# Writing only the padding rows that can still be needed: fills of a routing buffer replaced by eight fills at counted places

## The chip, the core and the metric

The kernel runs on one core of one Trainium2 chip. The metric is device time in microseconds (us) from start to end of the launch. The engines are TensorE (PE; its weight loads are shown apart as PEld), VectorE (DVE), ScalarE (ACT), GpSimd (POOL) and SyncE (SP), which here only issues DMAs. They meet through semaphores alone; each runs its own instructions in program order.

## What is computed

2048 tokens of 256 features pass one layer: layer norm, attention over a 64-row context with 16 heads, residual; then a second layer norm, a shared expert for every token and two of eight experts per token, chosen by a router, residual again.

```
x = x + tanh(g_xattn) * attention(layernorm(x), ctx)
y = layernorm(x)
scores = sigmoid(y @ W_gate_router);  sel = top_k(scores + expert_bias, 2)
w = scores[sel] / sum(scores[sel])
shared = (silu(y @ Wg_s) * (y @ Wu_s)) @ Wd_s
routed = sum over the two e in sel of  w_e * (silu(y @ Wg[e]) * (y @ Wu[e])) @ Wd[e]
x = x + tanh(g_ffn) * (shared + routed)
```

## The kernel before

**Tiles and stages.** The tokens are 16 tiles of 128 rows (T = 16). Weights are folded first. Then a software pipeline, `token_loop`, runs steps t = -3 to 15. In step t the engines do attention for tile t, the second norm of tile t-1 (`second_norm` on DVE, POOL and ACT), the shared expert's first half for tile t-2, and the scores of tile t+2. A short stretch with the last routing work and the second half of the shared expert follows. Then `expert_loop` runs 39 expert tiles of 128 rows, and the results are gathered and added.

**The order in one step.** POOL does the small arithmetic of the second norm (four instructions beginning at L575; they wait for DVE's `mv`, L1000), the multiply of the probabilities by `row_inv` (L595, waits for DVE's reciprocal at L1028), and the low half of one expert's weights (L601 in steps 2 to 9, L608 in steps 10 to 13; waits for ACT's high half). ACT then writes the normalized tile `xn2` (L689), PE transposes it (L1277), ACT copies the transpose (L695) and DVE subtracts (L983). PE then runs `attention(t)`, and DVE adds its result (L994) and takes the statistics (L997, L1000), which opens the next step. All these stand in program order on their engines.

**Routing.** Tiles are routed in batches (`BATCHES`). For a batch that ends before tile z, DVE chooses the experts in step z+1 (`choose`, L899 to L921), PE computes ranks in step z+2 (`rank`, L1265 to L1270) and DVE turns them into row numbers (`place`, L930 to L938, which also adds the batch's counts to `carry`). With them POOL scatters the rows of one tile, each twice (once per chosen expert), into `rows_dram` by two indirect DMAs (`put_rows`, L561). `rows_dram` has one area of REGION = 16 tiles per expert, filled from its start. The expert stage works on whole tiles of 128 rows, so the rows behind an expert's last token must hold padding: `pad_rows`, with a marker that sends their result nowhere. One more tile, `PAD_TILE`, is all padding.

**The fills.** SP writes padding over the areas ahead of the scatters: `fill_first` covers the first six tiles of each area (eight DMAs, L398), `fill_next(s)` the next tile of all eight areas (ten DMAs, L404), between the loads of the expert weights. A scatter of tile t waits for the fill that covers the rows it can reach (`filled`).

**The end of routing.** After the token loop POOL still scatters tiles 12 to 15. SP waits for all scatters and for the table `tile_src` (L958), loads addresses into registers and issues the gathers of the first four expert tiles (L473); PE transposes the first (L1371). In `second_norm` ACT waits, before it overwrites a slot of `xn2`, for the scatters of the tile that was in it eight tiles earlier (KEEP = 8).

Of the kernel before, what the change touches and what calls it, by code (L numbers as in the profile page):

```python
# [7 lines left out]
I32 = mybir.dt.int32  # L8
# [38 lines left out]
def flamingo_layer(nc, x, ctx_kv, g_xattn, g_ffn, Wq, bq, Wk, bk, Wv, bv, Wo, bo,  # L47
# [15 lines left out]
    with stack:  # L63
# [94 lines left out]
        tile_row = sb("tile_row", [1, Q + RING], I32)  # L158
        low_turns = sb("low_turns", [1, RING], I32)
# [78 lines left out]
        count_ps_done = sem("count_ps_done")  # L238
        pad_ready = sem("pad_ready")
        rows_put = [sem(f"rows_put{r}") for r in range(KEEP)]  # L240
        pads_put = sem("pads_put")
        filled = [sem(f"filled{s}") for s in range(REGION - FIRST + 1)]
# [149 lines left out]
        def fill_first(eng):  # L392

            eng.wait_ge(pad_ready, 3)
            eng.dma_start(rows_dram[PAD_TILE * P:(PAD_TILE + 1) * P, :], pad_rows[:, :]).then_inc(pads_put, 16)
            for e in range(E):
                area = rows_dram[e * REGION * P:(e * REGION + FIRST) * P, :]
                eng.dma_start(area.rearrange("(p r) d -> p r d", r=FIRST),  # L398
                              pad_rows[:, :].unsqueeze(1).to_broadcast([P, FIRST, ROW])).then_inc(filled[0], 16)

        def fill_next(eng, s):

            areas = rows_dram[0:PAD_TILE * P, :].rearrange("(e s p) d -> s p e d", s=REGION, p=P)
            eng.dma_start(areas[FIRST - 1 + s], pad_rows[:, :].unsqueeze(1).to_broadcast([P, E, ROW])).then_inc(filled[s], 16)  # L404

# [4 lines left out]
        def _(sp):  # L410
# [22 lines left out]
            fill_first(sp)  # L433
# [4 lines left out]
            for e in range(E):  # L438
                q = e % 2
                after(sp, w_lo_done, e - 1)  # L440
                for half, W in enumerate((Wg, Wu)):
                    sp.dma_start(raw_w[q][:, :, half * F:(half + 1) * F],
                                 W[e:e + 1, :, :].rearrange("o (k p) f -> p (o k) f", p=P)).then_inc(raw_loaded[q], 16)
                if e >= 2:
                    fill_next(sp, e - 1)
            for n in range(4):
# [8 lines left out]
                fill_next(sp, E - 1 + n)  # L455
# [6 lines left out]
            sp.wait_ge(pads_put, 16)  # L462
# [32 lines left out]
        def _(pool):  # L495
# [57 lines left out]
            def put_rows(t):  # L553

                if t == 0:
                    pool.wait_ge(filled[0], 16 * E)
                if t >= FIRST:
                    pool.wait_ge(filled[t - FIRST + 1], 16)
# [5 lines left out]
            def put_tile(t):  # L564

                b = [t < z for _, z in BATCHES].index(True)
                pool.wait_ge(slot_done, b + 1)
                pool.wait_ge(payload_done, b + 1)
                put_rows(t)
# [12 lines left out]
            def step(t, q):  # L582
# [27 lines left out]
                if t == T - 2:  # L610
                    put_tile(9)
# [3 lines left out]
            for t in range(BATCHES[4][0], T):  # L615
                put_tile(t)
# [190 lines left out]
        def _(dve):  # L807
# [115 lines left out]

            def place(b, last=False):
# [77 lines left out]
            def step(t, q):  # L1002
# [26 lines left out]
                if t == -1:  # L1029
                    B_low(range(HP // 2, HP))  # L1030
                if inside(v):
                    hidden(v)
# [13 lines left out]
                for b, (_, z) in enumerate(BATCHES):  # L1046
                    if z + 2 == t:
                        place(b)
# [98 lines left out]
        def _(pe):  # L1147
# [143 lines left out]
            def step(t, q):  # L1291
# [10 lines left out]
                if inside(t):  # L1302
                    pe.wait_ge(norm_done, t + 1)
                    for h in range(2):
# [4 lines left out]
                        mm.then_inc(pT_done, 1)  # L1309
                if inside(v):  # L1310
                    shared_up(v, q)
# [11 lines left out]
                for b, (_, z) in enumerate(BATCHES):  # L1323
                    if z + 2 == t:
                        rank(b)
# [103 lines left out]
```

## Time and profile before

| | |
|---|---|
| time, median of 3 runs | 318.01 us (317.27 to 321.83) |
| the profiled execution | 318.01 us, its span 316.2 us |
| busy share PE / PEld / DVE / ACT / POOL | 87 / 78 / 79 / 48 / 51 % |
| DMA traffic | 49.73 MB, mean 157 GB/s |
| chain that ended last | PE 64%, DVE 20%, issue 6%, DMA 3% |

The span is the time from the first to the last instruction of the core; the profiled execution's own time is 1.8 us longer. Busy shares are averages over stages with different limits, so what one stage is limited by is read from its own rows. "The chain that ended last" is followed back from the last instruction to what released it, step by step.

### The profile page before, as it was taken

What the parts mean: (1) busy time and instruction counts of PE and PEld (TensorE: products, weight loads), DVE (VectorE), ACT (ScalarE), POOL (GpSimd) and SP (SyncE); (2) the same over time, 40 slices, a digit from 0 to 9 for tenths busy, and PEclk for the clock granted to TensorE, in tenths of its full rate; (3) what the DMA queues carried; (4) which work ended last, traced back from release to release, by engine and by line L of the source; (5) the groups of instructions that cost most, each with busy time, mean ns of one, the idle gap of its engine ahead of it and who ended that gap; (6) DMA issues with size and microseconds to landing.
All of it is one profiled execution on the core that took longest, in us unless ns stands there. A gap on an engine that the chain in (4) does not pass through costs nothing.

```text
span 316.2 us, 6379 instructions
## 1 busy us (share of the span) xinstructions
PE 275.7 (87%) x1721; PEld 248.2 (78%) x1722; DVE 249.4 (79%) x707; ACT 152.4 (48%) x387; POOL 159.8 (51%) x208
## 2 busy tenths in 40 slices
PE   2886997999989989989996779898899999999680
PEld 1876686899979979978995758696899999999460
DVE  0786889899999999899998574579776777777766
ACT  1182273556556556554653326554455555555210
POOL 7020222355536868878886775319434344444400
PEclk9997999999999999999998998999999999999877
DMA  6799994006655574767710122223343334444578
GB/s 179 254 356 326 289 293 124 0 1 188 185 187 163 177 228 131 228 212 228 229 39 32 55 85 84 87 68 103 100 127 109 103 111 125 119 121 150 162 256 275
DMA packets 45052, 49.73 MB, mean 157 GB/s; under 512 B 3976, under 2 KB 41698, under 8 KB 45026
## 3 DMA queue, kind: packets, MB, share of 16 engines
q1 hardware_dynamic: 39442, 38.85, 41.5%
q0 software_dynamic: 3408, 8.46, 7.9%
q10 hardware_dynamic: 2176, 2.10, 2.0%
q8 instruction: 13, 0.21, 0.3%
q14 instruction: 13, 0.11, 0.1%
HBM read 21.67 MB, written 28.64 MB: 159 GB/s over the span
## 4 chain that ended last, share of the span: by engine, by line
PE 64%; DVE 20%; issue 6%; DMA 3%; POOL 2%; SPq 2%; ACT 2%; another core or an unknown queue 0%; DVEq 0%; POOLq 0%; ACTq 0%
PE scores_ps L1216 7%; PE bank L1216 6%; PE scores_ps L1218 6%; PE scores_ps L1217 6%; PE bank L1218 6%; PE bank L1217 6%; PE scores_ps L1249 3%; DMA x_sb<-in_x_dram 3%; PE bank L1371 3%; PE bank L1202 2%; DVE probs L1043 2%; PE bank L1307 2%; PE bank L1249 2%; DVE row_max L1037 2%; PE bank L1161 2%
## 5 line engine op out<-in xcount | busy, mean ns | idle before, releaser
L630 POOL DMA_INDIRECT routed_dram<-probs,sct_idx x39 | 38.2, 979 | 55.4 <-ACT probs L796 52.3
L595 POOL TENSOR_TENSOR probs<-probs,row_inv 128x1024 f32<-128x1024 f32 x16 | 30.6, 1911 | 28.4 <-DVE row_inv L1028 28.2
L561 POOL DMA_INDIRECT rows_dram<-xn,slot_i x32 | 32.0, 1000 | 15.1 <-issue 11.7
L1216 PE MATMUL bank<-AB_hi,pT_hi 128*128 128x256 f32 x128 | 37.8, 295 | 0.0
L1218 PE MATMUL bank<-AB_hi,pT_lo 128*128 128x256 f32 x128 | 36.5, 285 | 0.0
L1217 PE MATMUL bank<-AB_lo,pT_hi 128*128 128x256 f32 x128 | 36.4, 285 | 0.0
L1216 PE MATMUL scores_ps<-AB_hi,xnT_hi 128*128 128x512 f32 x64 | 26.1, 407 | 7.4 <-DVE xnT_lo L1008 7.4
L711 ACT ACTIVATE probs<-probs 128x1024 f32<-128x1024 f32 x16 | 16.9, 1059 | 18.6 <-DVE probs L1043 18.6
L1217 PE MATMUL scores_ps<-AB_lo,xnT_hi 128*128 128x512 f32 x64 | 25.3, 395 | 0.0
L1218 PE MATMUL scores_ps<-AB_hi,xnT_lo 128*128 128x512 f32 x64 | 25.3, 395 | 0.0
L1216 PEld LDWEIGHTS bank<-AB_hi,pT_hi 128*128 128x128 f32 x128 | 24.9, 194 | 0.0
L1217 PEld LDWEIGHTS bank<-AB_lo,pT_hi 128*128 128x128 f32 x128 | 24.9, 194 | 0.0
L1218 PEld LDWEIGHTS bank<-AB_hi,pT_lo 128*128 128x128 f32 x128 | 24.8, 194 | 0.0
L1019 DVE TENSOR_TENSOR pT_lo<-bank,pT_hi 128x512 fp32r<-128x512 f32 x32 | 20.5, 683 | 1.2 <-ACT pT_hi L731 0.8
L1037 DVE TENSOR_REDUCE row_max<-scores_ps 128x16 f32<-128x1024 f32 x16 | 19.5, 1221 | 2.4 <-PE scores_ps L1218 1.2
L1216 PEld LDWEIGHTS scores_ps<-AB_hi,xnT_hi 128*128 128x128 f32 x64 | 12.0, 188 | 11.3 <-DVE xnT_lo L1008 9.1
L1104 DVE TENSOR_TENSOR xnT_lo<-bank,xnT_hi 128x256 fp32r<-128x256 f32 x39 | 16.6, 425 | 4.2 <-ACT xnT_hi L781 3.1
L1043 DVE TENSOR_TENSOR probs<-scores_ps,row_max 128x1024 f32<-128x1024 f32 x16 | 19.5, 1216 | 0.1
L1024 DVE TENSOR_REDUCE row_sum<-probs 128x16 f32<-128x1024 f32 x16 | 19.4, 1209 | 0.2 <-ACT probs L711 0.2
L731 ACT ACTIVATE pT_hi<-bank 128x512 fp32r<-128x512 f32 x32 | 17.2, 594 | 4.6 <-PE bank L1307 4.4
L695 ACT ACTIVATE xn2T_hi<-bank 128x256 fp32r<-128x256 f32 x16 | 6.2, 385 | 26.0 <-PE bank L1277 24.2
L1307 PE MATMUL bank<-ident,probs 128*128 128x128 f32 x128 | 16.7, 273 | 0.0
(223 smaller groups left out, 864.2 us busy)
## 6 DMA issues: line engine op xcount, KB each, us to landing
rows_dram<-pad_rows SPq DMA_DIRECT2D x10, 1040.0 KB, 6.8
rows_dram<-pad_rows SPq DMA_DIRECT2D x8, 780.0 KB, 12.5
probs<-rows_dram SPq DMA_DIRECT2D x30, 130.0 KB
x_sb<-in_x_dram SPq DMA_DIRECT2D x2, 1024.0 KB, 10.1
AB_free<-routed_dram SPq DMA_DIRECT2D x4, 512.0 KB, 3.8
AB_free<-routed_dram SPq DMA_DIRECT2D x8, 256.0 KB, 5.4
out_dram<-x_sb ACTq DMA_DIRECT2D x8, 256.0 KB, 2.3
raw_buf<-in_L_ffn_Wg_dram SPq DMA_DIRECT2D x8, 192.0 KB, 2.5
```

Source lines behind the costliest of these rows:

```text
L561: nc.gpsimd.indirect_dma_start(rows_dram[:, :], bass.IndirectOffsetOnAxis(ap=slot_i[:, t, k:k + 1], axis=0), xn2[:, t % KEEP, :], None).th ...
L595: nc.gpsimd.tensor_tensor(pr, pr, row_inv[:, :].unsqueeze(2).to_broadcast([P, H, KV]), ALU.mult).then_inc(norm_done, 1)
L630: nc.gpsimd.indirect_dma_start(routed_dram[:, :], bass.IndirectOffsetOnAxis(ap=sct_idx[(k - 2) % (2 * RING)][:, 0:1], axis=0), y_sb[ks][:, ...
L731: nc.scalar.activation(pT_hi[:, 4 * h:4 * h + 4, :], pT_ps[h][:, :].rearrange("p (c s) -> p c s", c=4), ACT.Copy).then_inc(pT_hi_done, 1)
L1019: nc.vector.tensor_tensor(pT_lo[:, 4 * h:4 * h + 4, :], pT_ps[h][:, :].rearrange("p (c s) -> p c s", c=4), pT_hi[:, 4 * h:4 * h + 4, :].bi ...
L1024: nc.vector.tensor_reduce(row_sum[:, :], prob[1 - q][:, :].rearrange("p (h k) -> p h k", k=KV), AX_X, ALU.add).then_inc(sum_done, 1)
L1037: nc.vector.tensor_reduce(row_max[:, :], sc, AX_X, ALU.max).then_inc(max_done, 1)
L1043: nc.vector.tensor_tensor(prob[q][:, :].rearrange("p (h k) -> p h k", k=KV), sc, row_max[:, :].unsqueeze(2).to_broadcast([P, H, KV]), ALU. ...
L1216: nc.tensor.matmul(out_ap, a_hi, b_hi, start=first, stop=False)
L1217: nc.tensor.matmul(out_ap, a_hi, b_lo, start=False, stop=False)
L1218: return nc.tensor.matmul(out_ap, a_lo, b_hi, start=False, stop=last)
L1307: mm = nc.tensor.transpose(pT_ps[h][:, c * P:(c + 1) * P], prob[q][:, (4 * h + c) * P:(4 * h + c + 1) * P], ident[:, :])
```

## The change

The fills ahead of the scatters are gone. Instead, once tiles 0 to 11 are routed, PE sums the counts of all tiles so far (`count` on batch 3) into `count_ps`, which then holds the first row in each area that no routed token has taken. DVE copies it to `pad_row` (`pad_rows_at`), SP loads the eight numbers into registers and writes PAD_ROWS = 5 tiles of padding from that row on in each area: eight DMAs of 640 rows, 5.3 MB, in place of 18 DMAs with 17 MB. (8 x 6 x 128 and 10 x 8 x 128 rows of 1040 bytes are 17.0 MB; 8 x 640 rows are 5.3 MB.) Rows of tiles 0 to 11 are scattered without waiting for any fill. The rows of tiles 12 to 15 go over padding, so POOL waits for all pads (`pads_put`) before their eight DMAs. REGION grows by one tile.

Four more things move. The batches become (0,4), (4,7), (7,10), (10,12), then as before. In a step, PE's `rank` stands behind the transposes of the probabilities and ahead of the shared expert, where it stood behind the scores; DVE's `place` stands behind the reciprocal, where it stood behind the subtraction of the maxima. POOL's scatters stand at the end of a step, behind multiply and low halves, where they stood between norm and multiply. And they are dealt to steps otherwise: tile 0 in step 6, 1 in 7, 2 and 3 in 8, 4 in 9, 5 and 6 in 10, none in 11, 7 and 8 in 12, 9 in 13, 10 in 14, 11 in 15.

```diff
-REGION = T
+REGION = T + 1
-BATCHES = [(0, 3), (3, 6), (6, 9), (9, 12), (12, 14), (14, 15), (15, 16)]
-FIRST = 6
+BATCHES = [(0, 4), (4, 7), (7, 10), (10, 12), (12, 14), (14, 15), (15, 16)]
+COUNTED = 3
+PAD_ROWS = T - BATCHES[COUNTED][1] + 1
...
+        def put_pads(eng):
+
+            regs = [eng.alloc_register(f"pad{r}") for r in range(E)]
+            eng.wait_ge(pad_row_done, 1)
+            eng.load(regs, pad_row[0:1, :])
+            for r in regs:
+                at = eng.snap(r, min_val=0, max_val=(PAD_TILE - PAD_ROWS) * P)
+                eng.dma_start(rows_dram[bass.ds(at, PAD_ROWS * P), :].rearrange("(p r) d -> p r d", r=PAD_ROWS),
+                              pad_rows[:, :].unsqueeze(1).to_broadcast([P, PAD_ROWS, ROW])).then_inc(pads_put, 16)
...
-            fill_first(sp)
...
-                if e >= 2:
-                    fill_next(sp, e - 1)
+            sp.wait_ge(pad_ready, 3)
+            sp.dma_start(rows_dram[PAD_TILE * P:(PAD_TILE + 1) * P, :], pad_rows[:, :]).then_inc(pads_put, 16)
...
-                fill_next(sp, E - 1 + n)
+
+            put_pads(sp)
...
-            sp.wait_ge(pads_put, 16)
+            sp.wait_ge(pads_put, 16 * (E + 1))
...
-                if 6 <= t < T - 1:
-                    put_tile(t - 6)
-                if t == T - 1:
-                    put_tile(10)
-                    put_tile(11)
...
-                if t == T - 2:
-                    put_tile(9)
+                if t == 6:
+                    put_batch(0, slice(0, 1))
...
+                if t == 10:
+                    put_batch(1, slice(1, 3))
+                if t == 12:
+                    put_batch(2, slice(0, 2))
...
             second_norm(T - 1)
-            for t in range(BATCHES[4][0], T):
-                put_tile(t)
+            pool.wait_ge(pads_put, 16 * (E + 1))
+            put_batch(4)
+            put_batch(5)
+            put_batch(6)
...
+            def pad_rows_at():
+
+                dve.wait_ge(pads_ps_done, 1)
+                nc.vector.tensor_copy(pad_row[:, :], count_ps[0:1, :]).then_inc(pad_row_done, 1)
```

GpSimd in step 12 of the kernel before: `mv` is the statistics, `AB_lo` the low half of Wd, the DMA with `slot_i` a scatter.

```order
L575 TENSOR_TENSOR ve<-mv,eps_col 128x1 [waits xn2_done,mv2_done]
L576 TENSOR_TENSOR neg_mean<-mv,minus_one 128x1
L578 TENSOR_TENSOR rstd<-ve,minus_half 128x1 [waits ln2_step]
L580 TENSOR_TENSOR shift<-neg_mean,rstd 128x1 [waits ln2_step]
L561 DMA rows_dram<-xn,slot_i 16512x260 [waits filled1,xn2_done,payload_done,slot_done]
L561 DMA rows_dram<-xn,slot_i 16512x260 [waits xn2_done]
L595 TENSOR_TENSOR probs<-probs,row_inv 128x1024 [waits inv_done]
L608 TENSOR_TENSOR AB_lo<-raw_buf,AB_hi 128x1024 [waits wd_hi_done]
```

The same step of the changed kernel, and the norm of step 13 behind it.

```order
L570 TENSOR_TENSOR ve<-mv,eps_col 128x1 [waits xn2_done,mv2_done]
L571 TENSOR_TENSOR neg_mean<-mv,minus_one 128x1
L573 TENSOR_TENSOR rstd<-ve,minus_half 128x1 [waits ln2_step]
L575 TENSOR_TENSOR shift<-neg_mean,rstd 128x1 [waits ln2_step]
L585 TENSOR_TENSOR probs<-probs,row_inv 128x1024 [waits inv_done]
L598 TENSOR_TENSOR AB_lo<-raw_buf,AB_hi 128x1024 [waits wd_hi_done]
L556 DMA rows_dram<-xn,slot_i 17536x260 [waits xn2_done,payload_done,slot_done]
L556 DMA rows_dram<-xn,slot_i 17536x260 [waits xn2_done] x3
L570 TENSOR_TENSOR ve<-mv,eps_col 128x1 [waits xn2_done,mv2_done]
```

One tile's scatters stood ahead of the multiply; now two tiles' stand behind the low half, directly ahead of the next step's norm. Step 10 reads the same.

GpSimd behind the last step of the token loop, before: the scatters of tiles 12 to 15 follow the last norm.

```order
L580 TENSOR_TENSOR shift<-neg_mean,rstd 128x1 [waits ln2_step]
L561 DMA rows_dram<-xn,slot_i 16512x260 [waits filled7,xn2_done,payload_done,slot_done]
L561 DMA rows_dram<-xn,slot_i 16512x260 [waits xn2_done]
L561 DMA rows_dram<-xn,slot_i 16512x260 [waits filled8,xn2_done,payload_done,slot_done]
L561 DMA rows_dram<-xn,slot_i 16512x260 [waits xn2_done]
```

And in the changed kernel.

```order
L575 TENSOR_TENSOR shift<-neg_mean,rstd 128x1 [waits ln2_step]
L556 DMA rows_dram<-xn,slot_i 17536x260 [waits payload_done,xn2_done,slot_done,pads_put]
L556 DMA rows_dram<-xn,slot_i 17536x260 [waits xn2_done] x3
L556 DMA rows_dram<-xn,slot_i 17536x260 [waits xn2_done,payload_done,slot_done]
L556 DMA rows_dram<-xn,slot_i 17536x260 [waits xn2_done]
```

The eight scatters are the same; the first of them now waits for every pad DMA.

## Rows read from the trace of the kernel before

**Rows 1.** The page: its head, the pad fills of the steps, one weight load.
```profile
span 316.2 us, 6379 instructions
...
rows_dram<-pad_rows SPq DMA_DIRECT2D x10, 1040.0 KB, 6.8
...
raw_buf<-in_L_ffn_Wg_dram SPq DMA_DIRECT2D x8, 192.0 KB, 2.5
```
**Rows 2.** Busy time by stretch; after it granted clock, DMA share, GB/s.
```profile
25.00:30.00 5.00, 4.41 (x27) 4.41 (x28) 2.64 (x8) 1.47 (x2) 0.00 (x0) 0.66 1.10 350
30.00:35.00 5.00, 3.99 (x23) 3.16 (x22) 4.49 (x17) 0.87 (x2) 2.32 (x4) 1.00 1.08 294
...
40.00:45.00 5.00, 5.00 (x24) 4.31 (x24) 4.55 (x8) 4.74 (x9) 1.24 (x1) 1.00 1.11 302
```
**Rows 3.** GpSimd in step 12: start us, us, line, operation, [idle before].
```profile
150.67 0.19 POOL L575 TENSOR_TENSOR ve<-mv,eps_col 128x1 f32<-128x1 f32 x1
...
152.41 1.06 POOL L561 DMA_INDIRECT rows_dram<-xn,slot_i  x1 [0.62 <-issue]
...
154.76 1.91 POOL L595 TENSOR_TENSOR probs<-probs,row_inv 128x1024 f32<-128x1024 f32 x1
156.63 2.40 POOL L608 TENSOR_TENSOR AB_lo<-raw_buf,AB_hi 128x1024 fp32r<-128x1024 f32 x1
```
**Rows 4.** GpSimd in step 2, which has no scatter, and the next norm.
```profile
64.50 0.19 POOL L575 TENSOR_TENSOR ve<-mv,eps_col 128x1 f32<-128x1 f32 x1 [2.25 <-DVE mv L1000]
...
67.65 1.90 POOL L595 TENSOR_TENSOR probs<-probs,row_inv 128x1024 f32<-128x1024 f32 x1 [2.05 <-DVE row_inv L1028]
...
72.49 0.19 POOL L575 TENSOR_TENSOR ve<-mv,eps_col 128x1 f32<-128x1 f32 x1 [0.95 <-DVE mv L1000]
```
**Rows 5.** VectorE in steps 12 and 13.
```profile
150.25 0.18 DVE L1000 BATCH_NORM_AGGREGATE mv<-stats 128x2 f32<-128x6 f32 x1
...
153.10 0.25 DVE L1028 RECIPROCAL row_inv<-row_sum 128x16 f32<-128x16 f32 x1
...
155.38 0.41 DVE L983 TENSOR_TENSOR xn2T_lo<-bank,xn2T_hi 128x256 fp32r<-128x256 f32 x1
...
158.19 0.18 DVE L1000 BATCH_NORM_AGGREGATE mv<-stats 128x2 f32<-128x6 f32 x1
```
**Rows 6.** TensorE and ScalarE in step 12.
```profile
154.04 0.38 PE L1277 MATMUL bank<-ident,xn 128*128 128x128 f32 x2
...
154.74 1.05 ACT L755 ACTIVATE AB_hi<-raw_buf 128x1024 fp32r<-128x1024 f32 x1
```
**Rows 7.** A step with expert choice, busy time by engine.
```profile
132.00:142.00 10.00, 9.28 (x62) 8.37 (x60) 9.45 (x32) 6.92 (x17) 7.46 (x9) 1.00 0.65 194
```
**Rows 8.** GpSimd, the norm in step 15.
```profile
177.54 0.20 POOL L575 TENSOR_TENSOR ve<-mv,eps_col 128x1 f32<-128x1 f32 x1
```
**Rows 9.** Who waits for that norm: TensorE, then VectorE.
```profile
179.44 0.44 PE L1277 MATMUL bank<-ident,xn 128*128 128x128 f32 x2 [1.69 <-ACT xn L689]
...
180.33 0.43 DVE L983 TENSOR_TENSOR xn2T_lo<-bank,xn2T_hi 128x256 fp32r<-128x256 f32 x1 [1.37 <-ACT xn2T_hi L695]
```
**Rows 10.** VectorE in step 14.
```profile
168.81 0.18 DVE L1000 BATCH_NORM_AGGREGATE mv<-stats 128x2 f32<-128x6 f32 x1
...
171.33 0.25 DVE L1028 RECIPROCAL row_inv<-row_sum 128x16 f32<-128x16 f32 x1
```
**Rows 11.** The last two row scatters, first gather, first expert transposes.
```profile
195.67 0.96 POOL L561 DMA_INDIRECT rows_dram<-xn,slot_i  x1 [2.11 <-DVE slot_i L933]
196.94 0.96 POOL L561 DMA_INDIRECT rows_dram<-xn,slot_i  x1 [0.31 <-issue]
...
201.35 1.53 SPq L473 DMA_DIRECT2D probs<-rows_dram  x3
...
203.74 0.41 PE L1371 MATMUL bank<-ident,probs 128*128 128x128 f32 x2 [0.67 <-ACT AB_free L760]
```
**Rows 12.** A stretch at the lower clock.
```profile
171.00:175.00 4.00, 4.00 (x22) 4.00 (x23) 2.02 (x9) 0.39 (x1) 3.67 (x3) 0.61 0.20 71
```

More of the change, by code:

```diff
@@ L158, in flamingo_layer @@
         tile_row = sb("tile_row", [1, Q + RING], I32)
+        pad_row = sb("pad_row", [1, E], I32)
         low_turns = sb("low_turns", [1, RING], I32)
@@ L238, in flamingo_layer @@
         count_ps_done = sem("count_ps_done")
+        pads_ps_done = sem("pads_ps_done")
+        pad_row_done = sem("pad_row_done")
         pad_ready = sem("pad_ready")
@@ L241, in flamingo_layer @@
         pads_put = sem("pads_put")
-        filled = [sem(f"filled{s}") for s in range(REGION - FIRST + 1)]
         tile_row_done = sem("tile_row_done")
@@ L562, in put_rows, with put_batch @@
                                                  xn2[:, t % KEEP, :], None).then_inc(rows_put[t % KEEP], 16)
-            def put_tile(t):
-                b = [t < z for _, z in BATCHES].index(True)
+            def put_batch(b, part=slice(None)):
                 pool.wait_ge(slot_done, b + 1)
                 pool.wait_ge(payload_done, b + 1)
-                put_rows(t)
+                for t in list(range(*BATCHES[b]))[part]:
+                    put_rows(t)
             def second_norm(w):
@@ L609, in step @@
                                             Wd_hi[:, part, :].bitcast(F32), ALU.subtract).then_inc(wd_lo_done, 1)
-                if t == T - 2:
-                    put_tile(9)
+                if t == 6:
+                    put_batch(0, slice(0, 1))
+                if t == 7:
+                    put_batch(0, slice(1, 2))
+                if t == 8:
+                    put_batch(0, slice(2, 4))
+                if t == 9:
+                    put_batch(1, slice(0, 1))
+                if t == 10:
+                    put_batch(1, slice(1, 3))
+                if t == 12:
+                    put_batch(2, slice(0, 2))
+                if t == 13:
+                    put_batch(2, slice(2, 3))
+                if t == 14:
+                    put_batch(3, slice(0, 1))
+                if t == 15:
+                    put_batch(3, slice(1, 2))
             token_loop(step, between)
             second_norm(T - 1)
-            for t in range(BATCHES[4][0], T):
-                put_tile(t)
+            pool.wait_ge(pads_put, 16 * (E + 1))
+            put_batch(4)
+            put_batch(5)
+            put_batch(6)
             def late_add(z):
@@ L1030, in step @@
                     B_low(range(HP // 2, HP))
+                for b, (_, z) in enumerate(BATCHES):
+                    if z + 2 == t:
+                        if b == COUNTED:
+                            pad_rows_at()
+                        place(b)
                 if inside(v):
@@ L1309, in step @@
                         mm.then_inc(pT_done, 1)
+                for b, (_, z) in enumerate(BATCHES):
+                    if z + 2 == t:
+                        rank(b)
+                        if b == COUNTED:
+                            count(range(*BATCHES[b]), pads_ps_done)
                 if inside(v):
@@ L1322, in step @@
                     mm.then_inc(scores_done, 1)
-                for b, (_, z) in enumerate(BATCHES):
-                    if z + 2 == t:
-                        rank(b)
                 if inside(w):
```

16 lines of the change are left out of this document (removed).

## The prediction, made before the changed kernel was run

> **What bounds the kernel now.** I read the page first, then the chain of waits, and then the timelines of the stages that the change touches: the steps with scatters (6 to 15) and the stretch from step 14 to the first expert tile. The profiled execution took 318.01 us, the median of the runs shown, with a span of 316.2 us [rows 1]; 1.8 us lie around it, and I add them to the span I forecast.
>
> In the token loop a plain step takes 7.9 us, from one `mv` on DVE to the next [rows 5], and is TensorE's. A step with a choice of experts is DVE's: it is busy in 9.45 of 10 us around one [rows 7], and the one of step 13 takes 10.6 us [rows 5, 10]. GpSimd is nobody's bound, but it is nearly full in steps 10 to 13: in step 12 the norm starts at 150.67, the scatters at 152.41, the multiply at 154.76, and the low half ends at 156.63 + 2.4 = 159.03 [rows 3]: 8.4 us of work against 7.9. The last scatter ends at 197.90, the first gather is issued at 201.35 and PE opens the expert stage at 203.74 [rows 11]; from there the expert stage and the end take 112.5 us, which the change does not touch.
>
> **Removed: the early fills.** Eight plus ten DMAs with 17 MB leave SP's queue. What do they cost now? Nothing that I can find: no weight conversion waits for a load, and no scatter waits for a fill. Step 12 had a fill running and took 7.9 us [rows 5]; step 2, ahead of the first of the ten, took 8.0 (norm at 64.50, the next at 72.49 [rows 4]). I take 0, between 0 and 1 us gained.
>
> **Moved: rank and place.** PE's rank now waits for the choice of the step before, but behind a choice PE waits at its scores for DVE anyway, until after that choice. Place is the same work at an earlier point of the same DVE step, and none of what it now precedes has a consumer that is out of other work. The first choice has four tiles in place of three, the fourth two in place of three. Together 0, between -0.5 and +0.5.
>
> **Moved: the scatters behind the low half.** This is the first large term. The multiply waits for DVE's reciprocal, which ends 3.1 us after the opening `mv` (153.10 + 0.25 - 150.25) [rows 5]; with nothing between norm and multiply GpSimd idles there for about 2 us, as it does in step 2 (2.05 us) [rows 4]. The scatters used to fill this hole. Now a step 10 or 12 runs on GpSimd, counted from `mv`: multiply until 3.1 + 1.9 = 5.0; low half from ACT's high half, which ends at 5.5 (154.74 + 1.05 - 150.25) [rows 6], until 5.5 + 2.4 = 7.9 [rows 3]; four scatters, three pitches of 1.27 and one of 0.96 [rows 11], with 0.3 to start 5.1 us, until 13.0. The next norm is due 7.95 + 0.25 = 8.2 after `mv`, so it is late by 4.8 us. How much is forgiven? From norm to DVE's L983 the shortest chain is 180.33 - 177.54 = 2.8 us, through PE's transpose at 179.44 [rows 8, 9]. In step 12 L983 started 155.38 - 150.25 = 5.1 after `mv` [rows 5], and would have been ready at 0.25 + 2.8, so 2.1 us are forgiven on DVE; PE's transpose at 154.04 [rows 6] forgives 1.6. The late norms fall in steps 11 and 13, and both are steps with a choice, where DVE has no slack [rows 7]. Each loses 4.8 - 2.1 = 2.7 us, together 5.4. Steps 7 to 10 are late by 1.3 to 2, about what is forgiven: 0, at most 0.6. The bounds of this term are 0 (if something lets GpSimd run ahead) and 7. Step 14, with its one tile, does not count: the pads do not need its norm.
>
> **Added: the pads on the path.** This is the second. Counted from the `mv` that opens step 14 (before: 168.81 [rows 10]):
> - DVE's reciprocal ends 2.8 after it [rows 10], then the copy to `pad_row`, as small as its neighbours, 0.2: 3.0.
> - SP wakes, loads eight registers, issues: 1.5. The nearest row is the gather, issued 3.45 us after the last scatter ended [rows 11], which holds that scatter's landing (at most 2.5, below) and such a load: bounds 1 and 2.
> - Eight DMAs, 5.32 MB. With nothing but fills in the queues the engines moved 294 and 302 GB/s [rows 2]: 17.9 us at 297. The fixed part of a DMA is at most the 2.5 us of a small weight load [rows 1]. The scatters of tiles 10 and 11 move 0.53 MB in the same time, 1.8 us if all of it falls in: I take 0.9. Together 21.3. Bounds: 15.2 + 2.5 at the 350 GB/s of the busiest stretch [rows 2]; and (1065 KB in 6.8 - 2.5 us, 248 GB/s [rows 1]) 21.5 + 2.5 + 1.8.
> - Only then GpSimd scatters tiles 12 to 15. Eight at a pitch of 1.27 [rows 11] with the last of 0.96 and 0.3 to wake: 10.1. Before, they ran as soon as each tile's slots were there, beside the shared expert.
> - From the last scatter to the first gather 3.45, to PE's transpose 2.4 [rows 11].
>
> The sum is 3.0 + 1.5 + 21.3 + 10.1 + 3.45 + 2.4 = 41.8 us. Before, the same stretch took 203.74 - 168.81 = 34.9. So this costs 6.9 us. What hid routing before was PE's and ACT's shared expert, which ended just before 203.74; it now ends seven us before its successor can start. Queued behind GpSimd's wait are the scatters and the late adds; SP, and through it everybody, waits for the former.
>
> The Trainium skill, DMA: Bandwidth & Descriptors, Anatomy of one DMA, gives about 2.0 us plus the bytes at 436 GB/s. By this the pads would be an estimated 14.2 us in place of 21.3 and the result 324.2 us. The rows speak against it here: rows of 1040 bytes moved at about 300 GB/s with the DMA share above 1 [rows 2].
>
> **Clock.** After TensorE had waited for the norm in step 14, it ran four us at a granted clock of 0.61 [rows 12], that is mostly at 1.2 GHz, and lost 0.39 x 4 = 1.6 us. The expert stage will now open behind a wait of seven us. I take 1.0, between 0 and 1.6, because the first expert tiles wait for other engines anyway.
>
> **Sum.** 5.4 + 6.9 + 1.0 = 13.3 us. Span 316.2 + 13.3 = 329.5, time 331.3 us.
>
> **The rivals.**
>
> *The late norms are absorbed.* If the scatters take less of GpSimd behind a low half, or the choice steps have slack, the 5.4 goes: 325.9 us. For it: every prior step absorbed 8.4 us of GpSimd work. Against it: the hole of 2 us is seen, and cannot be filled by later work.
>
> *The pads land early too.* At 350 GB/s, without the scatters' share and clock loss: 331.3 - 5.4 - 2.7 - 0.9 - 1.0 = 321.3 us, no difference that counts. For it: 350 was reached, with reads and writes mixed. Against it: pure fills stayed at 300. The skill's formula, above, points this way as well; it would take the late norms out too to bring it inside 2%.
>
> *Everything costs more.* Fills at 248 GB/s, the whole 1.8, and a late norm in step 14: about 337 us or more.
>
> *Faster.* Place: the ten steps that carried a fill next. Mechanism: 17 MB of writes slow the engines' own reads of the on-chip memory or the scatters, and their going shortens each step. It comes out even if each of ten steps gets 1.3 us shorter, and at 2 us a step ends at 311 us. Against it: steps 2 and 12, above. What PE waits for in step 15, 1.69 us [rows 9], does not carry that far, and for the last scatter to end at 197.90 again [rows 11] the pads must land by 187.8: issued at 168.8 + 4.5 = 173.3, with 2.5 of fixed time, 5.3 MB in 12 us are 443 GB/s.
>
> **How the numbers follow.** The forecast has 0.58, the absorbed norms 0.23, the early pads 0.10, the costlier case 0.05, faster 0.04. A range of 323.5 to 337 holds the first two and a part of the third's upper side; it takes in 0 to 7 for the norms (down 5.4, up 1.6) and the bounds of the pads. A measurement of this kernel tells about 2% (6.4 us) from no change: slower from 324.4. So slower 0.84, within 2% 0.12, faster 0.04.
>
> **What the profile of the changed kernel would show.** If right: GpSimd idle about 2 us between norm and multiply in every step; its norms of steps 11 and 13 begin 4 to 5 us behind `mv`, with DVE's L983 waiting 2 to 3 us there; `mv` of step 14 five us later than 168.8; pad DMAs issued over about 17 us or queued, landing 20 us after the first; GpSimd waiting for them for 10 us; first gather about 3.5 us after the last scatter; PE idle 6 to 8 us before the first expert tile. It would be wrong if the pads land within 15 us, if L983 does not wait in steps 11 and 13, or if plain steps get shorter than 7.9 us.

## The result, and the profile after

The changed kernel takes 331.94 us (331.52 to 333.2, four runs) against 318.88 us for the kernel before in the same comparison: a ratio of 1.0405, with a 95% interval of 1.0320 to 1.0492. The profiled execution took 331.99 us with a span of 330.2 us, 14.0 us more than before [rows 1]. The page first: its span, the total of traffic, the two groups in which GpSimd waits, and the pad DMAs.

```profile
span 330.2 us, 6385 instructions
...
HBM read 21.67 MB, written 16.93 MB: 117 GB/s over the span
...
L585 POOL TENSOR_TENSOR probs<-probs,row_inv 128x1024 f32<-128x1024 f32 x16 | 30.5, 1906 | 33.9 <-DVE row_inv L1041 33.9
L556 POOL DMA_INDIRECT rows_dram<-xn,slot_i x32 | 31.9, 997 | 20.1 <-DMA rows_dram<-pad_rows 11.5
...
rows_dram<-pad_rows SPq DMA_DIRECT2D x8, 650.0 KB, 10.6
```

The writes fell by 11.7 MB, from 28.64 to 16.93 MB. No plain step of the loop gained from that: they still take 8.0 us, and step 9, which follows a step with two tiles' scatters, takes 8.7, and step 12, behind the late step 11, 8.4. The lost time lies in three places.

**Steps 11 and 13.** GpSimd in step 12 and at its next norm (start, length, line, operation, idle before and its releaser), which answers to [rows 3]:

```profile
156.28 1.91 POOL L585 TENSOR_TENSOR probs<-probs,row_inv 128x1024 f32<-128x1024 f32 x1 [1.82 <-DVE row_inv L1041]
159.18 2.39 POOL L598 TENSOR_TENSOR AB_lo<-raw_buf,AB_hi 128x1024 fp32r<-128x1024 f32 x1 [0.99 <-ACT AB_hi L763]
161.72 1.06 POOL L556 DMA_INDIRECT rows_dram<-xn,slot_i  x1
...
165.61 0.96 POOL L556 DMA_INDIRECT rows_dram<-xn,slot_i  x1 [0.30 <-issue]
166.60 0.20 POOL L570 TENSOR_TENSOR ve<-mv,eps_col 128x1 f32<-128x1 f32 x1
```

VectorE from the end of step 12 to step 14, the answer to [rows 5, 10]:

```profile
153.10 0.18 DVE L1013 BATCH_NORM_AGGREGATE mv<-stats 128x2 f32<-128x6 f32 x1
...
161.50 0.18 DVE L1013 BATCH_NORM_AGGREGATE mv<-stats 128x2 f32<-128x6 f32 x1
...
169.64 0.42 DVE L996 TENSOR_TENSOR xn2T_lo<-bank,xn2T_hi 128x256 fp32r<-128x256 f32 x1 [2.88 <-ACT xn2T_hi L703]
...
174.48 0.18 DVE L1013 BATCH_NORM_AGGREGATE mv<-stats 128x2 f32<-128x6 f32 x1
...
176.99 0.25 DVE L1041 RECIPROCAL row_inv<-row_sum 128x16 f32<-128x16 f32 x1
177.16 0.09 DVE L935 CAST pad_row<-bank 1x8 int32<-1x8 f32 x1
```

Read the first fence from the holes: GpSimd idles 1.82 us for the reciprocal, then 0.99 for the high half, and only then come four scatters. They end where the next norm begins, at 166.60, while its `mv` was there at 161.50: 5.1 us late. VectorE hands on only a part of it, 2.88 us at 169.64, since it had other work until then. The step takes 174.48 - 161.50 = 13.0 us where step 13 took 10.6 [rows 5, 10]. Step 11 is the same picture: norm at 145.40 for an `mv` of 140.26, a wait of 2.66 us at 148.19, 12.8 us in all. `mv` of step 14 comes 5.7 us later than before. That is 6.5 us counted from the start of the loop, by which is meant here the `mv` that opens step 1: it came at 56.7 us before and at 55.9 after. In the profiles of this case it lies between 55.8 and 58.2, with the fills and without them, for no cause that the traces show; where two profiles are compared below, it is said when they are lined up at it. Of the 6.5, steps 11 and 13 lose 5.1 against the steps with a choice before (12.8 and 13.0 against 10.1 and 10.6), steps 9 and 12 another 1.1.

**The pads.** First SyncE's DMAs, then GpSimd's first and last scatter behind them, then TensorE's first expert transposes, the answer to [rows 11]:

```profile
178.23 12.64 SPq L402 DMA_DIRECT2D rows_dram<-pad_rows  x8
213.39 1.45 SPq L472 DMA_DIRECT2D probs<-rows_dram  x3
```
```profile
200.93 1.04 POOL L556 DMA_INDIRECT rows_dram<-xn,slot_i  x1 [11.51 <-DMA rows_dram<-pad_rows]
...
209.87 0.96 POOL L556 DMA_INDIRECT rows_dram<-xn,slot_i  x1 [0.30 <-issue]
```
```profile
215.54 1.42 PE L1389 MATMUL bank<-ident,probs 128*128 128x128 f32 x4 [9.80 <-DMA probs<-rows_dram]
...
218.35 0.52 PE L1232 MATMUL bank<-W_hi,xnT_hi 128*128 x1
218.67 0.52 PE L1233 MATMUL bank<-W_lo,xnT_hi 128*128 x1
```

From `mv` of step 14 to the first expert transpose it is 215.54 - 174.48 = 41.1 us, 34.9 before [rows 10, 11]: 6.1 us more. GpSimd stands 11.5 us at the pads, and TensorE, out of the shared expert's work, 9.8 us at the gather.

**The expert stage.** From there to the end it is 330.2 - 215.54 = 114.7 us, 112.5 before: 2.2 us more. Stretches of the kernel after: busy time by engine, then granted clock, DMA share, GB/s.

```profile
180.00:190.00 10.00, 8.01 (x59) 7.17 (x58) 7.32 (x33) 3.51 (x11) 5.50 (x12) 1.00 1.05 322
190.00:200.00 10.00, 8.41 (x47) 7.18 (x48) 6.43 (x38) 6.08 (x18) 0.00 (x0) 1.00 0.94 251
...
214.00:220.00 6.00, 4.12 (x13) 3.26 (x14) 1.07 (x4) 1.13 (x4) 0.00 (x0) 0.50 0.39 111
218.00:224.00 6.00, 6.00 (x26) 5.78 (x26) 2.48 (x10) 1.85 (x6) 0.00 (x0) 0.59 0.17 44
224.00:230.00 6.00, 5.53 (x40) 5.11 (x39) 4.82 (x16) 3.58 (x12) 3.45 (x4) 1.00 0.33 94
```

A granted clock of 0.50 is the lower level, 1.2 of 2.4 GHz. The products at 218.35 and 218.67 follow each other at 0.32 us; at the full clock that pitch is 0.18.

The three places make up the whole difference of the spans: 5.7 + 6.1 + 2.2 = 14.0 us.

### The profile page after: what moved, and what is told of

Read it like the earlier page. It is cut to its first block, busy times and chain, and to the rows that moved or that the text cites. A ratio compares the mean times of both kernels' runs of the same rounds, so it can differ in the third digit from the quotient of the medians.

```text
span 330.2 us, 6385 instructions
## 1 busy us (share of the span) xinstructions
PE 279.2 (85%) x1724; PEld 251.2 (76%) x1725; DVE 248.5 (75%) x708; ACT 153.6 (47%) x387; POOL 160.6 (49%) x208
## 3 DMA queue, kind: packets, MB, share of 16 engines
HBM read 21.67 MB, written 16.93 MB: 117 GB/s over the span
## 4 chain that ended last, share of the span: by engine, by line
PE 43%; DVE 18%; POOL 12%; issue 12%; DMA 6%; SPq 5%; ACT 2%; DVEq 0%; POOLq 0%; ACTq 0%
POOL rows_dram L556 6%; PE bank L1232 5%; PE scores_ps L1232 4%; PE bank L1233 4%; PE bank L1234 4%; PE scores_ps L1233 4%; PE scores_ps L1234 4%; DMA x_sb<-in_x_dram 3%; PE bank L1389 3%; POOL probs L585 2%; PE bank L1218 2%; DVE pT_lo L1032 2%; DVE row_sum L1037 2%; DMA routed_dram<-probs,sct_idx 2%; DVE probs L1061 2%
## 5 line engine op out<-in xcount | busy, mean ns | idle before, releaser
L556 POOL DMA_INDIRECT rows_dram<-xn,slot_i x32 | 31.9, 997 | 20.1 <-DMA rows_dram<-pad_rows 11.5
L1232 PE MATMUL bank<-AB_hi,pT_hi 128*128 128x256 f32 x128 | 38.5, 301 | 0.0
L1232 PEld LDWEIGHTS bank<-AB_hi,pT_hi 128*128 128x128 f32 x128 | 25.6, 200 | 0.0
L1233 PEld LDWEIGHTS bank<-AB_lo,pT_hi 128*128 128x128 f32 x128 | 25.6, 200 | 0.0
L1234 PEld LDWEIGHTS bank<-AB_hi,pT_lo 128*128 128x128 f32 x128 | 25.3, 198 | 0.0
L1234 PE MATMUL scores_ps<-AB_hi,xnT_lo 128*128 128x512 f32 x64 | 25.3, 395 | 0.0
L1233 PE MATMUL scores_ps<-AB_lo,xnT_hi 128*128 128x512 f32 x64 | 25.3, 395 | 0.0
L1389 PE MATMUL bank<-ident,probs 128*128 128x128 f32 x60 | 12.4, 291 | 10.2 <-DMA probs<-rows_dram 9.8
L789 ACT ACTIVATE xnT_hi<-bank 128x256 fp32r<-128x256 f32 x39 | 15.2, 390 | 10.6 <-PE bank L1389 10.4
## 6 DMA issues: line engine op xcount, KB each, us to landing
rows_dram<-pad_rows SPq DMA_DIRECT2D x8, 650.0 KB, 10.6
```

The costliest lines, as they stand in the source:

```text
L556: nc.gpsimd.indirect_dma_start(rows_dram[:, :], bass.IndirectOffsetOnAxis(ap=slot_i[:, t, k:k + 1], axis=0), xn2[:, t % KEEP, :], None).th ...
L1232: nc.tensor.matmul(out_ap, a_hi, b_hi, start=first, stop=False)
L1233: nc.tensor.matmul(out_ap, a_hi, b_lo, start=False, stop=False)
L1234: return nc.tensor.matmul(out_ap, a_lo, b_hi, start=False, stop=last)
L1389: mm = nc.tensor.transpose(gT_ps[(k + 1) % 2][:, c * P:(c + 1) * P], xg[kn][:, c * P:(c + 1) * P], ident[:, :])
```

## The experiments

**Theory:** late norms (5 us), pads on the path (7 us) and the low clock (1 to 2 us) add up, and nothing else counts. **Rivals:** rank and place cost something of their own; the late norms hide behind the pads or the other way round; the pads' time is set by something else than their bytes. The kernel before took 318.67, 318.14 and 317.45 us in the three sets of runs, which hold experiments 1 to 4; 5 to 8; and 9 and 10. "Resumed" below is GpSimd's first scatter behind the pads.

**1. Rank and place alone.** The kernel before, with its fills and scatters, the new batches, and the two calls moved.

```diff
-BATCHES = [(0, 3), (3, 6), (6, 9), (9, 12),
+BATCHES = [(0, 4), (4, 7), (7, 10), (10, 12),
 # place(b): behind the reciprocal; rank(b): ahead of the shared expert
```

> The kernel before with the new batches and the new places of rank and place alone; fills and scatters as before. Theory (two costs, late norms and late pads, and nothing from rank and place): the mv that opens step 14 stays at 168.8 +- 0.5 us and the time at 318 to 319 us. Rival (the loss in the token loop comes from rank waiting for the choice ahead of the shared expert, not from GpSimd): that mv comes 5 to 6 us later and the time is about 324 us.

Measured: 320.85 us, ratio 1.0052 (1.0005 to 1.0100). `mv` of step 14 came at 169.4, and step 7 became 9.2 us long: with four tiles in the first batch, tile 0's row numbers are made in step 6 itself, and here the scatter still stood ahead of the multiply, so that multiply and low half end late and the norm of step 7 behind them. GpSimd in step 6:

```profile
101.40 1.24 POOL L561 DMA_INDIRECT rows_dram<-xn,slot_i  x1 [2.38 <-DVE slot_i L933]
```

So this part costs about 0.5% in this form. In the kernel after the scatter stands behind the multiply and step 7 takes 8.1 us.

**2. With the scatters moved as well.** The kernel of experiment 1 with `put_tile` at the end of the step and two tiles in steps 8, 10 and 12, as in the changed kernel; fills as before.

```diff
-                if 6 <= t < T - 1:          # between norm and multiply
-                    put_tile(t - 6)
+                # at the end of the step
+                for n in {6: (0,), 7: (1,), 8: (2, 3), 9: (4,), 10: (5, 6),
+                          12: (7, 8), 13: (9,), 14: (10,), 15: (11,)}.get(t, ()):
+                    put_tile(n)
```

> As rank_alone, and in addition the scatters of the changed kernel: at the end of the step, two tiles in steps 8, 10 and 12; fills as before, no late pads. Theory: L983's successor waits 2.7 us in steps 11 and 13, mv of step 14 comes 5.7 us late, and since nothing behind it has slack the time is about 324 us (318.9 + 5.7 = 324.6). Rival (the loss comes with the late pads only, or with rank and place): the same time as rank_alone.

Measured: 323.98 us, 1.0183 (1.0130 to 1.0235). VectorE in steps 11 and 13:

```profile
149.66 0.42 DVE L978 TENSOR_TENSOR xn2T_lo<-bank,xn2T_hi 128x256 fp32r<-128x256 f32 x1 [2.90 <-ACT xn2T_hi L690]
...
170.82 0.42 DVE L978 TENSOR_TENSOR xn2T_lo<-bank,xn2T_hi 128x256 fp32r<-128x256 f32 x1 [2.86 <-ACT xn2T_hi L690]
...
176.45 0.18 DVE L995 BATCH_NORM_AGGREGATE mv<-stats 128x2 f32<-128x6 f32 x1
```

The late norms are there without any pad: two waits of 2.9 us and `mv` of step 14 5.8 us late beside experiment 1, once the starts of the loops (57.1 and 55.9) are lined up. Together with rank and place they make 318.67 into 323.98, 5.3 us. Of this the moved scatters bring 3.1 (323.98 - 320.85), not 5.8: the old dealing had the four scatters of tiles 10 and 11 between norm and multiply of step 15, and without them that step takes 6.9 us in place of 9.3. The `mv` that closes it is 3.8 us late and the first gather 3.4, lined up. So the expectation was wrong in that nothing behind the late `mv` has slack; its 324 us came out by luck, because rank and place added 2.2.

**3. The pads alone.** The changed kernel with the scatters placed and dealt as before.

```diff
+                if 6 <= t < T - 1:          # between norm and multiply
+                    put_tile(t - 6)
-                if t == 10:                 # at the end of the step, and so on
-                    put_batch(1, slice(1, 3))
```

> The changed kernel with its late pads, but the scatters back between norm and multiply and dealt as in the kernel before. Theory: no wait of 2.7 us in steps 11 and 13, mv of step 14 at 168.8; behind it the stretch to the first expert transpose takes 41 us in place of 35 and the expert stage opens at the lower clock (2 us): 318.9 + 6.1 + 2.2 = 327 us. Rival (the two terms overlap, so that the pads would be hidden if the loop were not late, or the other way round): 319 to 321 us, or still 332.

Measured: 330.19 us, 1.0360 (1.0302 to 1.0417), three us more than expected and nearer to the rival's 332. The loop did what it should: no step with a choice over 10.3 us, and the pads were issued three us earlier than in the changed kernel, 5.3 when the starts of the loops (58.2 and 55.9) are lined up. But half of that was lost again. SyncE, then GpSimd:

```profile
175.26 14.00 SPq L402 DMA_DIRECT2D rows_dram<-pad_rows  x8
```
```profile
200.59 1.04 POOL L556 DMA_INDIRECT rows_dram<-xn,slot_i  x1 [10.71 <-DMA rows_dram<-pad_rows]
```

25.3 us from issue to resumption in place of 22.7; the first expert transpose comes 2.7 us earlier, lined up, and the time is 1.8 us shorter.

**4. One tile a step.** The changed kernel with its scatters at the end of the step, dealt evenly.

```diff
-                if t == 10:                 # and the eight others
-                    put_batch(1, slice(1, 3))
+                for n in {14: (8, 9), 15: (10, 11)}.get(t, (t - 6,) if t >= 6 else ()):
+                    put_tile(n)
```

> The changed kernel, scatters still at the end of the step, but one tile in each step from 6 to 13, two in steps 14 and 15. Theory (it is the second tile in steps 10 and 12 that makes the norm later than what is forgiven): GpSimd is late by about 2.2 us a step, DVE waits under 0.5 us, mv of step 14 within 1 us of 169.5, the time about 327 us. In step 15 the norm is late by one more tile, which the pads hide. Rival (the place behind the low half costs, whatever the number of tiles): 331 to 332 us.

Measured: 330.82 us, 1.0397 (1.0340 to 1.0454). Steps 11 and 13 are back at 10.3 and 10.1 us, `mv` of step 14 at 169.0. Again the pads left early and landed late:

```profile
172.77 15.41 SPq L402 DMA_DIRECT2D rows_dram<-pad_rows  x8
```
```profile
199.66 1.04 POOL L556 DMA_INDIRECT rows_dram<-xn,slot_i  x1 [13.21 <-DMA rows_dram<-pad_rows]
```

26.9 us. The rival's reason, that the place behind the low half costs by itself, falls with the steps, though its 331 to 332 us came nearer than the theory's 327. The loop starts at 57.0 here, so lined up the pads were issued 6.6 us earlier than in the changed kernel and the first expert transpose came 2.2 us earlier, and the measured gain is 1.1 us. The theory that the terms simply add was wrong; why was open.

**5. TensorE kept busy.** The changed kernel with 84 transposes, whose result nobody reads, on the idle TensorE before the expert stage.

```diff
             late_down(NB - 1)
+            for n in range(84):
+                nc.tensor.transpose(bank[0][:, 0:P], ident[:, :], ident[:, :])
             pe.wait_ge(tile_row_done, 1)
```

> The changed kernel with 84 more transposes of the identity on TensorE, into a bank that nobody reads, behind the last shared product and ahead of the wait for the first expert tile; they fill most of the ten idle microseconds. Theory (the expert stage is 2.2 us longer than before because TensorE opens it at half its clock after the wait): the stage from the first expert transpose to the end is 112.5 us again, time about 330 us. Rival (those 2 us come from gathers and other engines that start cold or late): no change, 332 us.

Measured: 331.05 us (329.57 to 333.39), 1.0419 (1.0354 to 1.0484); span 329.0. Stretches of this kernel, and two products behind its first expert transposes:

```profile
214.00:220.00 6.00, 5.40 (x40) 4.88 (x39) 1.88 (x7) 1.46 (x5) 0.00 (x0) 1.00 0.42 111
218.00:224.00 6.00, 6.00 (x41) 5.70 (x40) 4.07 (x16) 3.03 (x10) 0.00 (x0) 1.00 0.33 82
```
```profile
217.73 0.34 PE L1234 MATMUL bank<-W_hi,xnT_lo 128*128 x1
217.91 0.34 PE L1232 MATMUL bank<-W_hi,xnT_hi 128*128 x1
```

The clock stays at the upper level and the pitch is 0.18 us. From the first transpose to the end it is 329.0 - 215.87 = 113.1 us, 1.5 of the 2.2 us won back. In the measured times the 0.9 us cannot be told from nothing, and one pair of profiles is little. All the profiles together bear it out: the five that open this stage at a granted clock of 1.00 (the kernel before, experiments 2, 5, 7 and 8) need 111.9 to 113.1 us for it, and the seven with a stretch at 0.50 in its first eight us (the changed kernel and the others) need 113.5 to 115.0.

**6. The pads undisturbed.** The changed kernel, but tiles 10 and 11 too are scattered behind the wait for the pads.

```diff
-                if t == 14:
-                    put_batch(3, slice(0, 1))
-                if t == 15:
-                    put_batch(3, slice(1, 2))
             pool.wait_ge(pads_put, ...)
+            put_batch(3)
             put_batch(4)
```

> The changed kernel, with the scatters of tiles 10 and 11 moved behind the wait for the pads, so that no scatter runs beside the pad DMAs. They start at the same time. Theory (scatters beside the pads cost more than their bytes; in the runs with two and four more of them the pads moved at 277 and 274 GB/s in place of 294): the pads move at over 320 GB/s and land near 196.5 in place of 200.7, and with twelve scatters behind them the time is 332 to 333 us. Rival (only bytes count): they land near 199, and the time is about 335 us.

Measured: 335.15 us, 1.0549 (1.0492 to 1.0606). The rival held: GpSimd resumed at 199.3, not 196.5, and the time is the rival's 335.

```profile
178.55 11.41 SPq L402 DMA_DIRECT2D rows_dram<-pad_rows  x8
```
```profile
199.28 1.06 POOL L556 DMA_INDIRECT rows_dram<-xn,slot_i  x1 [9.61 <-DMA rows_dram<-pad_rows]
```

5.32 MB alone need 20.7 us. The four scatters beside them in the changed kernel cost the pads 2.0 us, little more than the 1.8 us of their bytes at 297 GB/s, and save four times 1.27 behind them.

**7. Counting one batch earlier.** Pads from the first row that tiles 0 to 9 leave free: seven tiles an expert, 7.5 MB, counted after batch 2; tiles 10 to 15 behind the wait.

```diff
-COUNTED = 3
+COUNTED = 2
+                if 7 <= t:                  # between norm and multiply; tile 0 at the end of step 6
+                    put_tile(t - 6)
             pool.wait_ge(pads_put, ...)
+            put_batch(3)
             put_batch(4)
```

> Late pads, but counted one batch earlier: after tiles 0 to 9, seven tiles of padding per area (7.5 MB), issued in step 12; scatters between norm and multiply, one tile a step; tiles 10 to 15 scattered behind the wait. Theory (the cost is that the pads land late, and can be hidden by issuing them two steps earlier): they land by about 184, GpSimd hardly waits for them, its twelve scatters start at the last norm (about 187) and end near 202.5, the first expert transpose comes at 207, the time is about 322 us. Rival (it is the bytes beside other traffic): the pads, 40% more, land only after 190 and the time stays above 327 us.

Measured: 329.48 us, 1.0355 (1.0289 to 1.0421), 7 us more than expected. The pads are off the path: they were issued at 156.43, GpSimd did not wait for them when it reached its first scatter behind them at 188.1, so the rival's reason falls too, and the first gather left at 205.73, 7.7 us earlier than in the changed kernel. It gained nothing there. What the engines waited for from 194 to 206 (in total, times, longest), where "remote" is a releaser that the trace does not show:

```profile
ACT AB_free L762 <- remote: 5.4, 1, 5.4
ACT lhT L703 <- remote: 4.3, 1, 4.3
DVE hot_val L937 <- remote: 3.8, 1, 3.8
PEld scores_ps L1259 <- issue: 3.7, 1, 3.7
PE scores_ps L1259 <- issue: 3.4, 1, 3.4
```
```profile
215.62 0.41 PE L1383 MATMUL bank<-ident,probs 128*128 128x128 f32 x2 [0.68 <-ACT AB_free L762]
```

ScalarE stands still for 9.7 us in two waits and TensorE for about as long, in part behind ScalarE, in the shared expert's second half, which itself is unchanged; VectorE waits 3.8. This half now ends last. The waits shown have no cause in the trace. Waits of this kind are in other kernels too, but shorter (the longest 1.1 us in the kernel before, 3.4 in experiment 2). What makes them is open.

**8. The scatters dealt otherwise, with the fills.** The kernel of experiment 1, without a scatter between norm and multiply in steps 6 and 12 (tile 0 stands at the end of step 6); an attempt to have rank and place moved at no cost.

```diff
-                if 6 <= t < T - 1:
+                if 7 <= t < 12:
                     put_tile(t - 6)
+                if t in (13, 14):
+                    put_tile(t - 5)
+                # at the end: tile 0 in step 6, 6 in step 11, 7 in step 12
```

> The kernel before with its fills, the new batches and the new places of rank and place, and the scatters dealt so that each norm finds GpSimd free: tile 0 at the end of step 6, tiles 1 to 5 between norm and multiply of steps 7 to 11, tiles 6 and 7 at the end of steps 11 and 12, tiles 8 and 9 between norm and multiply of steps 13 and 14. Theory: the long step 7 of rank_alone (9.2 us) is 8.1 again, and step 15's norm comes 0.5 us earlier, so 317.5 to 318.5 us, equal to or a little faster than before. Rival: rank and place cost something of their own, and it stays at 319.5 or more.

Measured: 320.84 us, 1.0081 (1.0045 to 1.0117). Step 7 is 8.1 us again, but step 13, whose `mv` came at 160.28, takes 12.2. GpSimd at its start, then TensorE behind it:

```profile
161.79 0.96 POOL L561 DMA_INDIRECT rows_dram<-xn,slot_i  x1 [0.31 <-issue]
162.77 0.20 POOL L575 TENSOR_TENSOR ve<-mv,eps_col 128x1 f32<-128x1 f32 x1
...
166.84 1.92 POOL L597 TENSOR_TENSOR probs<-probs,row_inv 128x1024 f32<-128x1024 f32 x1
```
```profile
171.74 0.28 PE L1268 MATMUL bank<-mask,upper 128*128 128x16 f32 x1 [1.84 <-DVE mask L923]
```

The scatters of tile 7 at the end of step 12 make the norm 2.5 us late, and those of tile 8 then stand ahead of the multiply, which begins 2.8 us after its reciprocal is done (at 164.04). TensorE's rank waits for the choice's mask, but it does so for 1.67 us in experiment 1 as well, where step 13 takes 10.5 us. And in experiment 4, with rank and place moved just so and one tile at the end of each step, step 13 takes 10.1. So the 12.2 go with two tiles of scatters around one norm, not with the rank's place; a run with only that changed is missing.

**9 and 10. An early start with few scatters beside.** Two kernels to settle experiments 3 and 4. Both are experiment 4 (no late norms). In 9, tiles 10 and 11 go behind the pads: four scatters beside, twelve behind. In 10, tiles 8 to 11 do: none beside, sixteen behind.

```diff
-                for n in {14: (8, 9), 15: (10, 11)}.get(t, (t - 6,) if t >= 6 else ()):
+                for n in {14: (8, 9)}.get(t, (t - 6,) if 6 <= t < 14 else ()):   # 9
+                for n in ((t - 6,) if 6 <= t < 14 else ()):                      # 10
                     put_tile(n)
```

> The kernel after with one tile scattered in each of steps 6 to 13, two in step 14, and tiles 10 and 11 behind the pad wait: no late norms, as in the version with one tile a step, but only four scatters beside the pads in place of eight, and twelve behind them in place of eight. Theory (the start of the pads counts one for one, and what lengthens them is the scatters beside them): mv of step 14 at 169, pads issued at 172.8, scatter resumed 22.7 us later at 195.5, twelve scatters in 15.3 us, first gather at 213.3, first expert transpose at 215.5, time 331.5 to 332. That is 3.3 us below the kernel with the undisturbed pads, and level with the kernel after. Rival (pads that start under the last steps of the loop land at about 199 whatever stands beside them): first transpose at 219 and 335 us.

> The same with tiles 8 to 11 all behind the pad wait: no scatter beside the pads, sixteen behind. Theory: pads issued at 172.8, scatter resumed 20.7 us later at 193.5 as for the undisturbed pads, sixteen scatters in 20.3 us, first gather at 216.3, first expert transpose at 218.5, time 334.5. Rival (work of the loop, not the scatters, slows the pads that start early): scatter resumed at 197 or later, first transpose at 222 or later, time 338 or more.

Measured: 332.15 us (1.0446, 1.0354 to 1.0538) and 335.02 us (1.0533, 1.0439 to 1.0628). SyncE and GpSimd of experiment 9, then of experiment 10:

```profile
171.74 13.71 SPq L402 DMA_DIRECT2D rows_dram<-pad_rows  x8
```
```profile
194.62 1.04 POOL L556 DMA_INDIRECT rows_dram<-xn,slot_i  x1 [6.87 <-DMA rows_dram<-pad_rows]
```
```profile
173.37 10.97 SPq L402 DMA_DIRECT2D rows_dram<-pad_rows  x8
```
```profile
193.99 1.06 POOL L556 DMA_INDIRECT rows_dram<-xn,slot_i  x1 [9.51 <-DMA rows_dram<-pad_rows]
```

22.9 and 20.6 us, the same as with a late start and as many scatters (22.7 and 20.7). The rival, that something in the loop slows pads that start early, falls. The table is the account of the stretch. Times are in us; the last two columns are counted from the start of the loop.

| kernel | pads issued | scatters beside | resumed after | scatters behind | first expert transpose | issued, from loop start | transpose, from loop start |
|---|---|---|---|---|---|---|---|
| 10 | 173.4 | 0 | 20.6 | 16 | 218.8 | 117.4 | 162.9 |
| 6 | 178.6 | 0 | 20.7 | 12 | 218.8 | 122.4 | 162.7 |
| changed kernel | 178.2 | 4 | 22.7 | 8 | 215.5 | 122.4 | 159.7 |
| 9 | 171.7 | 4 | 22.9 | 12 | 215.1 | 115.9 | 159.2 |
| 3 | 175.3 | 6 | 25.3 | 8 | 215.2 | 117.1 | 157.0 |
| 4 | 172.8 | 8 | 26.9 | 8 | 214.5 | 115.8 | 157.5 |

A scatter beside the pads costs (22.7 - 20.7) / 4 = 0.5 us with four of them and (26.9 - 20.7) / 8 = 0.8 with eight: the second four alone make the pads 26.9 - 22.9 = 4.0 us longer. Behind the pads a scatter costs a pitch of 1.27. Whatever makes the loop shorter leaves scatters over that have to be done in one of these two places. In the changed kernel the late norms cost 122.4 - 115.8 = 6.6 us, and for it four more scatters are done before the pads than in experiment 4. Done behind, as in 9, those four cost 4 x 1.27 = 5.1; beside, as in 4, 26.9 - 22.7 = 4.2. That is why taking the late norms away brings so little: of 6.6 us, 2.2 are left at the first expert transpose in 4. In 9 the first gather leaves 1.1 us earlier, but TensorE then has the shared expert to finish and opens the expert stage 0.5 us earlier; its step 15 took 11.2 us, behind a norm that was 2.6 us late and at a granted clock of 0.50 from 180 to 185.

## Why the prediction was right, and where not

It forecast 331.3 us and the kernel takes 331.9. Its steps, one by one:

- **Removed fills, 0:** as measured; plain steps stayed at 8.0 us with 11.7 MB less written. The rival "faster" rested on this and fell.
- **Late norms, 5.4:** steps 11 and 13 lost 5.1 us, the norms late by 5.1 (4.8 taken), VectorE's waits 2.66 and 2.88 (2.7 taken). Steps 9 and 12 lost 1.1 more, where the forecast had nothing, at most 0.6. Together with smaller losses it is 6.5 from the start of the loop, 5.7 in the times as they stand. Experiment 2 shows the late norms without late pads, experiment 4 shows them gone. What the moved scatters save in step 15 (experiment 2) the forecast did not see; the pads, counted from step 14, hide it.
- **The stretch of the pads, 6.9:** 6.1. Within it SyncE needed 177.25 to 178.23, 1.0 us (1.5 taken), the pads and the wake behind them 22.7 (21.3 + 0.3), from the last scatter to the gather 213.39 - 210.83 = 2.6 (3.45). The undisturbed 20.7 of experiment 6 bears out the sum of 2.5 fixed, 17.9 at 297 GB/s and 0.3 to wake; no run shows the parts one by one. What was mis-sized is the share of the scatters of tiles 10 and 11: 0.9 taken, 2.0 measured, just above its bound of 1.8. By the formula of the Trainium skill (DMA: Bandwidth & Descriptors, Anatomy of one DMA), which that page fits to DMAs issued by GpSimd, the pads would have taken an estimated 14.2 us. The measured 20.7 speaks against its use for this stream of 1040-byte rows, which SyncE issued.
- **Clock, 1.0, at most 1.6:** the expert stage is 2.2 us longer, and experiment 5 gives 1.5 of it to the clock. The stage is outside the bound of 1.6, the clock's share just inside it, and this term was mis-sized: TensorE idled 9.8 us, not the 6 to 8 forecast, and then ran not four but about seven us at the lower level. The other 0.7 us are within the 1.2 us by which the profiles that open at the full clock differ.
- **Rank and place, between -0.5 and +0.5:** the bound held. In experiment 4, which has both moved and no late norms, the loop from its start to `mv` of step 14 takes 112.0 us, 112.2 before. The +0.5% of experiment 1 show one gap in the reason given, that nothing they precede has a consumer out of work: GpSimd waits for tile 0's row numbers if its scatter stands ahead of the multiply. The +0.8% of experiment 8 go with its dealing of the scatters.
- **What was wrong in the reasoning:** the terms were treated as independent. The rival "the late norms are absorbed", with 325.9 us, supposed they could go and leave the rest as it was. Without them the kernel takes 330.8 (experiment 4) or 332.2 (experiment 9), not 326. The sum came out right because it counted the kernel as it is written, with its 4, 4 and 8 scatters in their places; as a list of what each repair would bring it would have misled. The same holds upward, less clearly: the scatters' move costs 3.1 us beyond rank and place (experiments 2 and 1), the pads with the old scatters and with rank and place 11.5 (experiment 3), and together it is 13.1, not 14.6. That difference is hardly more than the scatter of the runs.

Misses in size partly balanced each other (measured less forecast): -0.5 for SyncE and -0.9 for the gather against +1.1 for the sharing and +1.2 for the end stage; the closeness of 331.3 to 331.9 owes something to that.

No version was faster than the kernel before. Fewer than five tiles of padding per expert, which would shorten the one long term, wasn't tried: by the code, an expert can be chosen by every token of the last four tiles, which fills four tiles and reaches into a fifth.

## What to carry to other kernels

A transfer saved early is worth nothing if nobody waits for it, and its replacement, a third of the bytes, is worth its full length if it has to know a late result. Ask of each byte moved when its first reader needs it, not how many there are. Where work can stand in three places (in the loop, beside a long transfer, behind it), price one unit in each before taking the cost of one place for a gain to be had: here a scatter cost about 6.6 / 4 = 1.6, 0.5 to 0.8 and 1.27 us. And filling a hole in which an engine waits anyway, as the scatters between norm and multiply did, is free only until the instruction that fills it has a wait of its own.

## What the runs showed of the hardware

- A stream of 1040-byte rows from on-chip memory ran at 329 GB/s for six us from soon after its start and at 286 for the next six, undisturbed by scatters; this is the kernel of experiment 6, in stretches.

```profile
180.00:186.00 6.00, 4.85 (x39) 4.53 (x38) 3.93 (x11) 2.53 (x7) 1.01 (x4) 1.00 1.04 329
186.00:192.00 6.00, 4.97 (x33) 4.20 (x31) 4.96 (x33) 2.13 (x8) 1.02 (x4) 1.00 1.10 286
```

- Many scatters beside such a stream cost more than their bytes: 8 of 133 KB would be 3.6 us at 297 GB/s and made the pads 6.2 us longer, while 4, at 1.8 us, made them 2.0 to 2.3 us longer. Whether the rest is a price per row or per DMA is open.
- After 9.8 us without work TensorE had a granted clock of 0.50 for its first products and the full clock only some seven us later; with fill-in transposes it stayed at 1.00.
- Waits of 3.4 to 5.4 us on three engines, close together and with no releaser in the trace (experiment 7), stood where a lead of nearly eight us was lost. A step that is ready earlier on paper needs its run.
